# A two-layer graph network on eight cores: the last layer norm by halves, its last two row tiles on two engines

### What is the reference?

```python
h = jnp.einsum('bnf,fo->bno', x, W)
s1 = jnp.einsum('bno,o->bn', h, a[:F, 0]); s2 = jnp.einsum('bno,o->bn', h, a[F:, 0])
e = jax.nn.leaky_relu(s1[:, :, None] + s2[:, None, :], negative_slope=0.2)
attention = jax.nn.softmax(e + (1.0 - adj) * -1000000000.0, axis=-1)
out = jnp.einsum('bnm,bmo->bno', attention, h)
x = layernorm(x + out)        # (v - mean) / sqrt(var + eps) over the 256 features
```

### What does the change do?

The fourth block's norm is taken by halves of two row tiles, by the helpers that the first layer's last block uses already. The aggregation of half 0 stands in VectorE's program ahead of the residual of tile 2; the shifts of half 0 stand behind the aggregation of half 1. ScalarE normalises tiles 0 and 1 and then tile 2, VectorE tile 3 alone. The store of half 1 waits for one semaphore from each of these two engines.

```diff
@@ SyncE
-                for h, done, count in ((0, ln_done[2], NB * 2 - 1), (1, last_half, 1)):
-                    sp.wait_ge(done, count)
-                    sp.dma_start(out_v[NB - 1, :, half(h)], x1t[:, half(h), :]).then_inc(stored, 16)
+                sp.wait_ge(ln_done[2], NB * 2 - 1)
+                sp.dma_start(out_v[NB - 1, :, half(0)], x1t[:, half(0), :]).then_inc(stored, 16)
+                for done in last_two:
+                    sp.wait_ge(done, 1)
+                sp.dma_start(out_v[NB - 1, :, half(1)], x1t[:, half(1), :]).then_inc(stored, 16)
@@ GpSimd
-            rstd(2, NB - 1)
+            for h in range(2):
+                rstd_half(2, NB - 1, h)
@@ ScalarE
             normalise(2, NB - 1, 0, x1t)
+            act.wait_ge(ln_shift[2], NB + 1)
+            act.activation(x1t[:, 2, :], r1[:, 2, :], ACT.Identity, scale=rs[:, 1, 2:3], bias=nmr[:, 2:3]).then_inc(last_two[0], 1)
@@ VectorE, finish_last
                     if t > 0:
                         dve.wait_ge(acc_read, n * NT + t + AHEAD)
                         stats(2, t - 1)
+                    if t == 2:
+                        mean_half(2, n, 0)
                     if t < NT:
                         dve.wait_ge(lrz_made, n * NT + t + 1)
                         dve.scalar_tensor_tensor(r1[:, t, :], g_acc(t)[:, 1:F + 1], lrz[:, t:t + 1], x1s[:, n, t, :],
                                                  ALU.mult, ALU.add).then_inc(acc_read, 1)
-
-            def normalise_last(kind, dst, done):
-
-                dve.wait_ge(ln_shift[kind], NB)
-                if kind == 2:
-                    dve.wait_ge(stored, (NB - 1) * 16 + AHEAD)
-                for t in range(NT)[half(1)]:
-                    last = dve.tensor_scalar(dst[:, t, :], r1[:, t, :], rs[:, 1, t:t + 1], nmr[:, t:t + 1], ALU.mult, ALU.add)
-                last.then_inc(done, 1)
+                mean_half(2, n, 1)
+                for h in range(2):
+                    shifts_half(2, n, h)
+
+            def normalise_last():
+
+                dve.wait_ge(ln_shift[2], NB + 1)
+                dve.wait_ge(stored, (NB - 1) * 16 + AHEAD)
+                dve.tensor_scalar(x1t[:, 3, :], r1[:, 3, :], rs[:, 1, 3:4], nmr[:, 3:4], ALU.mult, ALU.add).then_inc(last_two[1], 1)
@@ VectorE, the end
             finish_last()
-            mean(2, NB - 1)
-            shifts(2, NB - 1)
-            normalise_last(2, x1t, last_half)
+            normalise_last()
```

More of the change, by code:

```diff
@@ L216, in adj_resnorm_kernel @@
         g_used, acc_done, lrz_made, acc_read = sem("g_used"), sem("acc_done"), sem("lrz_made"), sem("acc_read")
-        stored, last_half = sem("stored"), sem("last_half")
+        stored, last_two = sem("stored"), [sem(f"last_tile{t}") for t in (2, 3)]
         AHEAD = 1
```

### What did one profiled run look like?

How to read it: one execution, slowest core, us unless ns; L and a number is a source line. 1 busy time by engine, 2 the same in 40 slices (tenths; PEclk the granted TensorE clock), 3 DMA queues, 4 the chain that set the end, 5 groups by cost and what they waited for, 6 DMA issues and landing times.

```text
span 486.8 us, 12426 instructions; the slowest of 8 cores (484.4 to 486.8 us)
## 1 busy us (share of the span) xinstructions
PE 442.2 (91%) x5261; PEld 318.7 (65%) x5261; DVE 400.8 (82%) x712; ACT 317.8 (65%) x405; POOL 350.5 (72%) x300
## 2 busy tenths in 40 slices
PE   6998999999999989999989999889669999999992
PEld 3564766777776766777666767578336776676782
DVE  2446799999989898999899999988999898884734
ACT  2335867867648858658777647455347867869770
POOL 1243879889898899998899798888835555564661
PEclk9899999999999999999999999999999999999998
DMA  7998700851001024103111010001100000100102
GB/s 151 171 148 120 106 1 2 132 73 17 3 2 44 3 44 82 30 2 67 24 23 46 1 46 1 1 1 44 44 1 1 1 1 2 43 1 1 45 0 86
DMA packets 17254, 19.66 MB, mean 40 GB/s; under 512 B 1328, under 2 KB 15664, under 8 KB 17200
## 3 DMA queue, kind: packets, MB, share of 16 engines
q0 software_dynamic: 7488, 8.39, 12.6%
q1 hardware_dynamic: 9168, 9.97, 7.7%
q10 hardware_dynamic: 544, 0.52, 0.4%
HBM read 23.07 MB, written 2.10 MB: 52 GB/s over the span
## 4 chain that ended last, share of the span: by engine, by line
PE 47%; DVE 28%; ACT 10%; POOL 9%; issue 6%; POOLq 0%; ACTq 0%; DVEq 0%
PE R L1377 9%; PE S L1346 9%; DVE probs L876 9%; POOL prest L480 5%; PE S L1298 4%; PE R L1298 4%; DVE R L1060 4%; PE S L1500 3%; PE S L1501 3%; PE S L1502 3%; PE R L1373 3%; ACT probs L645 3%; DVE st L912 2%; DVE probs L1157 2%; PE R L1374 2%
## 5 line engine op out<-in xcount | busy, mean ns | idle before, releaser
L480 POOL TENSOR_TENSOR prest<-probs 128x1024 f16<-128x1024 f32 x96 | 182.6, 1916 | 37.8 <-ACT probs L645 37.5
L645 ACT ACTIVATE probs<-probs,lift 128x1024 f32<-128x1024 f32 x128 | 145.7, 1151 | 80.4 <-DVE probs L876 80.1
L876 DVE SCALAR_TENSOR_TENSOR probs<-S,limit 128x1024 f32<-128x1024 f32 x128 | 151.3, 1215 | 2.1 <-PE S L1346 1.9
L1346 PE MATMUL S<-Q,K 64*128 64x512 f16 x768 | 96.4, 378 | 10.1 <-DVE probs L876 8.8
L1373 PE MATMUL R<-V,probs 128*128 128x65 f16 x768 | 100.7, 194 | 4.1 <-DVE osb L903 1.6
L1373 PEld LDWEIGHTS R<-V,probs 128*128 128x128 bf16 x768 | 83.6, 113 | 29.9 <-issue 18.2
L1374 PE MATMUL R<-V,probs 128*128 128x64 f16 x768 | 100.6, 194 | 0.0
L1375 PE MATMUL R<-V,prest 128*128 128x65 f16 x768 | 99.4, 192 | 0.0
L1377 PE MATMUL R<-V,probs 128*128 128x65 f32 x512 | 89.7, 288 | 0.0
L1377 PEld LDWEIGHTS R<-V,probs 128*128 128x128 f32 x512 | 76.7, 190 | 0.0
L1375 PEld LDWEIGHTS R<-V,prest 128*128 128x128 f16 x768 | 72.4, 99 | 0.0
(11 more groups left out here) (180 smaller groups left out, 777.5 us busy)
## 6 DMA issues: line engine op xcount, KB each, us to landing
limit<-adj POOLq DMA_DIRECT2D x12, 512.0 KB, 11.6
xin<-x SPq DMA_DIRECT2D x4, 512.0 KB, 3.9
Q<-x1t SPq DMA_DIRECT2D x4, 512.0 KB, 2.9
out<-x1t SPq DMA_DIRECT2D x3, 512.0 KB, 2.9
probs<-x SPq DMA_DIRECT2D x2, 512.0 KB, 14.9
Q<-adj POOLq DMA_DIRECT2D x4, 256.0 KB, 4.2
xin<-x SPq DMA_DIRECT2D x2, 256.0 KB, 4.6
x1t<-x SPq DMA_DIRECT2D x1, 512.0 KB, 12.4
```

What stands on the lines that cost most here:

```text
L480: pool.tensor_tensor(prest[:, t % SLOTS, :, :], probs[:, t % SLOTS, :, :], pbf[:, t % SLOTS, :, :], ALU.subtract).then_inc(pool_rest_made, 1)
L645: act.activation(probs[:, t % SLOTS, :, :], probs[:, t % SLOTS, :, :], ACT.Exp, scale=1.0 / SC, bias=lift[:, 0:1]).then_inc(exped, 1)
L876: dve.scalar_tensor_tensor(probs[:, t % SLOTS, :, :], S[:, t % 2, :, :], -CLIP, limit[:, tile(t), blk(n)].unsqueeze(1).to_broadcast([P, 2, ...
L1346: last = pe.matmul(S[:, t % 2, e, :], lhsT=K[rows_e, kk, o, m * P:(m + 1) * P], rhs=Q[rows_e, n, qk * FT + o, :], start=(kk, qk) == passes ...
```

### How long did it take before?

| what | value |
|---|---|
| time, median of 3 runs | 490.71 us (lowest 490.4) |
| the profiled execution's own time | 488.68 us |
| its span on the slowest core (7) | 486.8 us |
| spans of the eight cores | 484.4 to 486.8 us |
| mean granted TensorE clock of the cores | 0.988 to 0.996 |
| busy on core 7: PE, DVE, ACT, POOL | 442.2, 400.8, 317.8, 350.5 us |

### What was expected?

The prediction took one chain of small operations and two stores in the last 7 us to set the end. The second store going out at 482.5 instead of 483.95 summed to 1.4 us, giving 489.3 us, range 488.2 to 490.5.

### Did it help?

The kernel needs nearly the same time, 0.22% less.

The changed kernel takes 488.92 us (median of 21 runs) against 489.64 us for the kernel before, which was run again beside it. The ratio is 0.9978 with a 95% interval of 0.9968 to 0.9987, so the change saves 1.1 us (0.6 to 1.6): real, and 0.2%. The two medians differ by only 0.7 us; the ratio is that of the means, 488.67 to 489.77 us, without two runs of the kernel before (505.2 and 509.67 us) that fell in a slower state of the chip.

The account below looks back on a forecast made before the run.

Parts of the forecast that it names:

- the forecast gain of 1.4 us: Sum for the last 7 us of every core: 1.4 us, 0.3% of the kernel, within 2% at chance 0.98.
- VectorE pays 0.3 us for aggregating tiles 0 and 1 in the middle and gets 0.2 us back at the end: Last block's norm: aggregating ahead of tile 2's residual costs 0.3 us, 0.2 returns; GpSimd's last add starts about 480.5, not 480.38.
- power and shifts over half the columns: Last block's norm: power over two columns takes 0.73 us against 1.04, two shifts 0.33 against 0.58.
- the first store is issued at about 481.95 and the second at 482.5: Kernel's end: ScalarE finishes two tiles at 481.9, just as the third comes free; second store at 482.5 instead of 483.95.
- the span ends a fixed time behind the second store's issue: Kernel's end: the span ends 2.9 us after the second store's issue, before at about 483.95 and 486.8.
- the cores' spans differ by more than the gain: Strongest opposing case: spans differ by 2.4 us; the slowest core's earlier work moving as much would give 491.7 us.

### Why was the prediction right, and which of its terms was off?

The forecast was 489.3 us, 1.4 us below the 490.71 known then, within 488.2 to 490.5. The kernel took 488.92 us, and 1.1 us (0.6 to 1.6) less than the kernel before, which itself came to 489.64 us over more runs. The sign held, and the forecast gain of 1.4 us lies inside the interval of the timed one. That the absolute time came within 0.4 us is partly luck: the base of 490.71 us, from three runs, was 1.1 us too high, which made up for a timed gain smaller than forecast.

The main cause of the gain is that ScalarE's two row tiles, and with them the first store, no longer wait for the statistics of all four. By halves, GpSimd's power for tiles 0 and 1 runs while VectorE finishes tiles 2 and 3. Times counted from VectorE's first reciprocal of the last block, and called times in the tail, show it: ScalarE starts at 4.49 us instead of 6.18, the first store is issued at 5.61 instead of 7.31, and the span ends at 8.96 instead of 10.65. With the halves taken back and all else left, the tail was 10.67 us long and the time 1.0015 of before.

Step by step:

- That VectorE pays 0.3 us for aggregating tiles 0 and 1 in the middle and gets 0.2 us back at the end: right in sum. VectorE's last aggregation starts 0.27 us later in the tail (3.99 us instead of 3.72) and takes 0.25 us instead of 0.38. GpSimd's last add starts at 4.33 us (480.24 - 475.91) against 4.19 before (480.38 - 476.19), 0.14 us later; 0.12 was forecast.
- That power and shifts over half the columns cost 0.73 and 0.33 us instead of 1.04 and 0.58: right, 0.71 and 0.33 were measured.
- That the first store is issued at about 481.95 and the second at 482.5, which is 5.76 and 6.31 us in the tail: measured 5.61 and 6.38. ScalarE was done with its two tiles 0.17 us before it could start the third, not just as that came free.
- That the span ends a fixed time behind the second store's issue, so that 483.95 becomes 482.5 and the gain is 1.4 us: this is the term that was mis-sized. The second issue did move by about as much (7.72 to 6.38 us in the tail, 1.34), but the tail gained 1.69 us. In the kernel before, the two halves' issues were 0.41 us apart and a half takes 0.77 us on the DMA engines, so the second half waited for the first, took 2.5 to 2.7 us to land where it takes 2.1 to 2.3 in the changed kernel, and the end hung on the first store, 3.34 us behind its issue. The tail gained what the first store gained. With the halves of the norm taken back, and the second issue at 7.79, the end came 2.88 us behind that issue and not 2.58. When both halves were put in one store, with the rows normalised just as early, the tail grew by 0.96 us; that shows what the data of the first half cost when they don't go ahead.
- The forecast took the whole change as one step. Taken apart, the last two tiles on two engines are worth 0 without the halves and 0.20 us of the tail with them (9.16 us where VectorE took both), though neither the times nor the mean spans resolve so little. It is the halves that made the second store matter, as they put the two issues 0.77 us apart: its issue + 2.58 us and the first's + 3.34 us now give 8.96 and 8.95 us.
- That the cores' spans differ by more than the gain, and a shift of the slowest core's earlier work could hide it: this did not turn the sign, but it blurs the size. The tail's 1.69 us reached the mean span of all cores as 1.47 ± 0.10 us (485.97 to 484.50) and the time as 1.1 us. Between these two stands the longest span of each run, which fell by 1.15 ± 0.17 us on average (487.38 to 486.23), as the spans of one run lay 3.0 us apart before and 3.4 us after. The time is that of the slowest core and contains more than its span: over the runs it was 2.2 us above the longest span before and 2.5 after, and 1.9 to 3.1 us in the other kernels. Why the cores spread more, and what sits in that difference, no row shows, so why 1.1 and not 1.7 us were timed stays open.

The Trainium skill, "DMA: Bandwidth & Descriptors", section "Queues, rings and completion order", says of the queue that SyncE issues to that each DMA engine takes descriptors in ring order, though a later one may finish its write before an earlier one. By that rule the second half's data start behind the first's on each engine. The trace agrees as far as it can show it: the second half took 2.5 to 2.7 us to land when it was issued 0.41 us behind the first, and 2.1 to 2.3 us when it was issued 0.77 us or more behind it.

### What carries over to other kernels?

Where a kernel ends in two stores on one queue, work out for each its issue plus the data still to move plus the landing, and take the later. With stores closer together than one takes to move (here 0.77 us), the first one's issue is the one to bring forward, and speeding up the work behind the second brings nothing; once they are further apart, it is the other way round. These runs show both cases, for two stores of equal size. A change in a short serial tail is best measured from a common operation at its head on all cores: the tail repeated within 0.1 to 0.5 us between cores whose spans differed by more than 2 us.

### What did the runs show of the hardware?

- From the issue of a 262 KB store to the first data on the DMA engines 0.83 us passed (slices of 0.08 us in the DMA view of the kernel before and of the changed one). The Trainium skill, "DMA: Bandwidth & Descriptors", section "Specifications", gives about 0.6 us as first-byte latency for this kind of queue; by the measurement it is 0.2 us more here, if the start of the issue instruction is the right point to count from.
- Behind the second issue the span ended 2.58 us later, of which 0.77 us are its data: the other 1.8 us passed without any compute engine of the core at work. The landing was recorded 2.1 to 2.3 us behind the issue, about 0.4 us ahead of the span's end.
- GpSimd's power cost 1.04 us for four columns and 0.71 for two, and its add 0.23 for either: halving the columns saved a third of the power and nothing of the add.
- One 524 KB store instead of two of 262 KB landed 3.2 to 3.3 us behind its issue on three cores of eight and 2.9 to 3.0 us on the other five, though its data were out equally soon on all. This was seen in one execution only.
